# A recommender kernel: three tiles of a fifth table scanned, thirteen copied row by row, scan and ending rearranged

## The diff under test

The scan covers a fifth table (21) for its first three tiles, and 13 tiles of it are copied row by row instead of 9, so 67 scans instead of 64 and 368 gathers instead of 375. At the start the small loads stand on other queues, the row numbers are computed in fewer steps, the first mask is made from a bank of its own, the low parts of slices 2 to 6 alternate between two PSUM banks, TensorE multiplies a slice's high parts before it waits for the low ones, and the index arithmetic of fields and copied rows stands between the low parts. In the last tile of a table VectorE reads the second bank before the last slice's low parts. Behind the last scan the transposes alternate between two banks, each of the last four tiles has a bank of its own, to which its earlier sums are carried by a matmul with the identity, and its ReLU and its product with W2 follow at once.

```diff
-SCANS = [25, 24, 23, 22]
+
+SCANS = [25, 24, 23, 22, 21]
+LAST_TILES = 3
...
-SP_TILES, ACT_TILES = 6, 3
+SP_TILES, ACT_TILES = 8, 5
...
-SCAN_US, GROUP_US, GATHER_US, LEAD_US = 5.9, 1.35, 1.25, 13.0
+
+SCAN_US, GROUP_US, GATHER_US, SCAN_LEAD_US, GATHER_LEAD_US = 5.8, 1.3, 1.255, 9.0, 9.0
...
-    scan = [(a, t) for a in range(tables) for t in range(tiles)]
+    scan = [(a, t) for a in range(tables) for t in range(tiles if a < tables - 1 else LAST_TILES)]
...
-    copy_beside = [n for n in range(MASKS + 1, len(scan) - 8) if (n + 1) % tiles]
     frees = {a * tiles + tiles - 1 for a in range(tables - 1)}
+    copy_beside = [n for n in range(MASKS, len(scan) - 6) if n not in frees]
...
-    finish_behind = {j: [q for q in range(quads) if q != last_quad and max(closes[q] + 1, left[0]) == j] for j in left}
-    finished = [(q * TOGETHER, TOGETHER) for j in left for q in finish_behind[j]]
-    finished += [(last_quad * TOGETHER + t, 1) for t in range(TOGETHER)]
+    finish_behind = {j: [q for q in range(quads) if min(max(closes[q] + 1, left[0]), alone[0] - 1) == j] for j in left}
+    finished = [(q * TOGETHER, TOGETHER) for j in left for q in finish_behind[j] if q != last_quad]
+    finished += [(jobs[j][1], 1) for j in alone]
     assert sum(count for _, count in finished) == tiles
+    assert max(closes) < alone[0] and len(alone) == len(others) + 1
...
+        def spread_of(m):
+            return h_ps[0] if m == 0 else spread_ps
...
+        def half_home(i, h):
+
+            return spread_ps if 2 <= i < SLICES and h == 1 else xt_ps
+
+        def turned_in(j):
+
+            return pick_ps[0] if j in left and (j - left[0]) % 2 else xt_ps
+
+        def sum_of(j):
+
+            if j not in alone:
+                return h_ps[jobs[j][1] // TOGETHER]
+            return ([pick_ps[1]] + [h_ps[q] for q in others])[alone.index(j)]
+
+
+        sums = table[0][:, :TOGETHER * P]
...
+            sp.dma_start(numbers[:], scan_numbers).then_inc(numbers_loaded, DMA_INC)
+            sp.dma_start(eye[:], ident).then_inc(eye_loaded, DMA_INC)
...
-                if i == LOADS - 1:
+                if i == SLICES - 1:
...
-                dve.wait_ge(ids_spread, max(m + 1, MASKS))
+                dve.wait_ge(ids_spread, 1 if m == 0 else max(m + 1, MASKS))
...
+            dve.wait_ge(numbers_loaded, DMA_INC)
+            nc.vector.scalar_tensor_tensor(out=held[:], in0=numbers[:, REACH:REACH + 1].broadcast_to([P, SLICES]), scalar=SLICES / REACH,
+                                           in1=numbers[:, :SLICES], op0=ALU.mult, op1=ALU.add).then_inc(scan_step, 1)
+            middle_of = (REACH - 1) / 2
+            nc.vector.tensor_scalar(middle[:], numbers[:, :REACH], middle_of, None, ALU.subtract).then_inc(scan_step, 1)
+
+
             dve.wait_ge(fields_loaded, DMA_INC)
-            wrapped(field_ids[:], wrap_fields[:], sparse_vocab, 2)
-            nc.vector.tensor_scalar(field_rows[:], wrap_fields[:], 0.0, float(sparse_vocab - 1), ALU.max, ALU.min).then_inc(field_rows_ready, 1)
-
-
-            nc.vector.tensor_scalar(wanted[:], wrap_fields[:, :, lowest:], 0.0, float(sparse_vocab - 1), ALU.max, ALU.min).then_inc(scan_step, 1)
-            dve.wait_ge(scan_step, 1)
-            nc.vector.tensor_scalar(reach_a[:], wanted[:], (REACH - 1) / 2, 1.0 / REACH, ALU.subtract, ALU.mult).then_inc(scan_step, 1)
-            dve.wait_ge(scan_step, 2)
-            nc.vector.tensor_scalar(reach_b[:], reach_a[:], MAGIC, None, ALU.add).then_inc(scan_step, 1)
+            scanned_ids = field_ids[:, :, lowest:]
+            nc.vector.tensor_scalar(near[:], scanned_ids, 0.0, float(sparse_vocab), ALU.is_lt, ALU.mult).then_inc(scan_step, 1)
             dve.wait_ge(scan_step, 3)
-            nc.vector.tensor_scalar(reach_f[:], reach_b[:], MAGIC, None, ALU.subtract).then_inc(scan_step, 1)
+            nc.vector.scalar_tensor_tensor(out=near[:], in0=near[:], scalar=middle_of, in1=scanned_ids,
+                                           op0=ALU.subtract, op1=ALU.add).then_inc(scan_step, 1)
             dve.wait_ge(scan_step, 4)
-            nc.vector.tensor_copy(reach_of[:], reach_f[:]).then_inc(scan_ready, 1)
-
-            dve.wait_ge(consts_loaded, 2 * DMA_INC)
-            nc.vector.tensor_scalar(held_first[:], numbers[:, REACH:REACH + 1], SLICES / REACH, None, ALU.mult).then_inc(scan_step, 1)
+            nc.vector.tensor_scalar(near[:], near[:], -middle_of, sparse_vocab - 1 - middle_of, ALU.max, ALU.min).then_inc(scan_step, 1)
             dve.wait_ge(scan_step, 5)
-            nc.vector.tensor_scalar(held[:], numbers[:, :SLICES], held_first[:, 0:1], None, ALU.add).then_inc(scan_step, 1)
+            nc.vector.tensor_scalar(reach_b[:], near[:], 1.0 / REACH, MAGIC, ALU.mult, ALU.add).then_inc(scan_step, 1)
             dve.wait_ge(scan_step, 6)
+            nc.vector.tensor_scalar(reach_of[:], reach_b[:], MAGIC, None, ALU.subtract).then_inc(scan_ready, 1)
             masks(0)
             low_part(0, 0)
+            masks(1)
             low_part(0, 1)
-            masks(1)
             masks(2)
             low_part(1, 0)
+            masks(3)
             low_part(1, 1)
-            masks(3)
-            for i in range(2, SLICES):
-                low_part(i, 0)
-                low_part(i, 1)
-            nc.vector.scalar_tensor_tensor(out=within[:], in0=reach_f[:], scalar=-float(REACH), in1=wanted[:],
+            low_part(2, 0)
+            low_part(2, 1)
...
+            low_part(5, 0)
+
+            dve.wait_ge(single_ids_loaded, DMA_INC)
+            nc.vector.tensor_scalar(single_rows[:], single_ids[:], 0.0, float(sparse_vocab), ALU.is_lt, ALU.mult).then_inc(single_step, 1)
+            low_part(5, 1)
+            dve.wait_ge(single_step, 1)
+            nc.vector.tensor_tensor(single_rows[:], single_rows[:], single_ids[:], ALU.add).then_inc(single_step, 1)
+            low_part(6, 0)
+            dve.wait_ge(single_step, 2)
+            nc.vector.tensor_scalar(single_rows[:], single_rows[:], 0.0, float(sparse_vocab - 1), ALU.max, ALU.min).then_inc(single_step, 1)
+            low_part(6, 1)
+            dve.wait_ge(single_step, 3)
+            nc.vector.tensor_scalar(single_at[:], single_rows[:], float(single_first), float(row_bytes), ALU.add, ALU.mult).then_inc(single_step, 1)
...
-                    select(n - 1, 1)
+                    if n - 1 not in frees:
+                        select(n - 1, 1)
                     add_up(n - 1)
                     if n + 1 < len(scan):
                         masks(n + 1)
                 if n in frees:
+
+                    i, last = split_at[n]
                     select(n, 0)
-                    for i in split_at[n]:
-                        low_part(i, 0)
-                        low_part(i, 1)
+                    low_part(i, 0)
+                    low_part(i, 1)
+                    select(n, 1)
+                    low_part(last, 0)
+                    low_part(last, 1)
...
                 for h in range(2):
-                    if i > 0 or h > 0:
-
-                        act.wait_ge(low_ready, 2 * i + h)
-                    nc.scalar.copy(xt_ps[:, :half], table[i % LOADS][:, h * half:(h + 1) * half]).then_inc(half_copied, 1)
+                    before = [2 * m + g + 1 for m in range(i + 1) for g in range(2) if (m, g) < (i, h) and half_home(m, g) is half_home(i, h)]
+                    if before:
+
+                        act.wait_ge(low_ready, before[-1])
+                    elif half_home(i, h) is spread_ps:
+
+                        act.wait_ge(mask_ready, MASKS)
+                    nc.scalar.copy(half_home(i, h)[:, :half], table[i % LOADS][:, h * half:(h + 1) * half]).then_inc(half_copied, 1)
...
-                nc.scalar.copy(xt[j % 2][:, :size], xt_ps[:, :size]).then_inc(moved, 1)
-
-            def relu(first, count, behind):
-                q, at = first // TOGETHER, first % TOGETHER * P
+                nc.scalar.copy(xt[j % 2][:, :size], turned_in(j)[:, :size]).then_inc(moved, 1)
+
+            def relu(j, first, count):
+
                 act.wait_ge(head_loaded, 3 * DMA_INC)
-                act.wait_ge(multiplied, behind + 1)
-                nc.scalar.activation(relu_h[:, first * P:(first + count) * P], h_ps[q][:, at:at + count * P], ACT.Relu,
+                act.wait_ge(multiplied, j + 1)
+                nc.scalar.activation(relu_h[:, first * P:(first + count) * P], sum_of(j)[:, :count * P], ACT.Relu,
                                      bias=b1_col[:, 0:1]).then_inc(relu_ready, 1)
...
             for j in left:
                 move(j)
                 for q in finish_behind[j]:
-                    relu(q * TOGETHER, TOGETHER, closes[q])
-            for first, count in finished[-TOGETHER:]:
-                relu(first, count, left[-1])
+                    if q == last_quad:
+                        act.wait_ge(multiplied, closes[q] + 1)
+                        nc.scalar.copy(sums, h_ps[q][:]).then_inc(sums_moved, 1)
+                    else:
```

(184 more changed lines are left out.)

11 lines of the change are left out of this document (2 added, 9 removed).

## What the kernel has to compute

```python
# 2048 samples; user and item tables 125000 x 64, 26 sparse tables of 12500 x 64, float32
ue = user_emb[user_ids]
ie = item_emb[item_ids]
se = vmap(lambda t, idx: t[idx], in_axes=(0, 1), out_axes=1)(sparse_tables, sparse_features)
concat = concatenate([ue, ie, se.reshape(B, -1)], axis=-1)      # 2048 x 1792
h = relu(concat @ W1 + b1)                                      # hidden 128
y = sigmoid(h @ W2 + b2)
```

## Where the time went without the edit

| | |
|---|---|
| time, median of 3 | 485.42 us (485.23 to 486.04) |
| profiled execution | 485.32 us, its span 483.4 us |
| PE busy | 455.8 us (94%) |
| POOL busy | 356.7 us (74%) |
| DVE busy | 290.9 us (60%) |
| ACT busy | 90.0 us (19%) |
| chain that ended last | PE 48%, POOL 32%, issue 12%, DVE 3%, DMA 2% |
| granted TensorE clock | full in nearly all slices, 0.75 over the last 20 us |
| one scan mask on DVE (L366, mean) | 1080 ns |
| one addition on DVE (L386, mean) | 1085 ns |
| four DVE operations on the copied rows' numbers | 43.67 to 47.28 us |

### One profiled run, no edit

One profiled execution on the slowest core, in us unless ns is written; L12 is line 12 of the kernel. 1 busy time (PEld: TensorE's weight loads), 2 busy tenths in 40 slices (PEclk: granted clock), 3 DMA queues, 4 the chain that ended last, 5 costly groups with the idle time before them and its releaser, 6 DMA issues.

```text
span 483.4 us, 9460 instructions
## 1 busy us (share of the span) xinstructions
PE 455.8 (94%) x2230; PEld 393.9 (81%) x2230; DVE 290.9 (60%) x331; ACT 90.0 (19%) x154; POOL 356.7 (74%) x380
## 2 busy tenths in 40 slices
PE   0997999999899999999899999999899999999974
PEld 0886888898788888888788888889788888888843
DVE  3679767566745765665665666666674655465400
ACT  3622022121300221221300221201300000000041
POOL 5777777777777777777777777777777777777771
PEclk9999999999999999999999999999999999999996
DMA  8863344344423343433344443324333333333541
GB/s 220 189 175 26 29 64 67 28 65 68 66 28 66 67 57 37 65 67 33 64 65 67 28 67 65 67 28 65 29 28 29 29 29 27 28 28 27 25 28 12
DMA packets 21922, 27.26 MB, mean 56 GB/s; under 512 B 10245, under 2 KB 12293, under 8 KB 21866
## 3 DMA queue, kind: packets, MB, share of 16 engines
q0 software_dynamic: 12000, 12.31, 30.8%
q1 hardware_dynamic: 8522, 13.94, 10.1%
q10 hardware_dynamic: 1344, 0.39, 0.4%
HBM read 26.61 MB, written 0.01 MB: 55 GB/s over the span
## 4 chain that ended last, share of the span: by engine, by line
PE 48%; POOL 32%; issue 12%; DVE 3%; DMA 2%; ACT 1%; POOLq 0%; ACTq 0%; DVEq 0%
PE pick_ps L558 37%; POOL x L318 28%; PE h_ps L620 5%; POOL x_kept L318 4%; PE h_ps L558 3%; PE xt_ps L609 2%; DMA field_ids<-n_r_sparse_features_dram 1%; DVE picked L378 1%; DVE low L357 1%; ACT xt_ps L498 1%; DMA x_kept<-L_rec_sparse_tables_dram,field_rows 1%; PE spread_ps L551 1%; DVE x_kept L386 0%; PE spread_ps L629 0%; ACT high L491 0%
## 5 line engine op out<-in xcount | busy, mean ns | idle before, releaser
L318 POOL DMA_INDIRECT x<-L_rec_sparse_tables_dram,field_rows x320 | 303.2, 947 | 97.6 <-issue 97.0
L558 PE MATMUL pick_ps<-high,mask 128*128 128x448 f32 x868 | 323.4, 373 | 10.2 <-DVE picked L378 6.8
L558 PE MATMUL pick_ps<-low,mask 128*128 128x448 f32 x868 | 317.3, 366 | 0.0
L378 DVE TENSOR_TENSOR picked<-pick_ps,one_hot 128x448 f32<-128x448 f32 x124 | 116.4, 942 | 140.0 <-PE pick_ps L558 138.7
L558 PEld LDWEIGHTS pick_ps<-high,mask 128*128 128x128 f32 x868 | 163.3, 188 | 25.9 <-DVE low L357 5.6
L558 PEld LDWEIGHTS pick_ps<-low,mask 128*128 128x128 f32 x868 | 163.6, 188 | 11.7
L506 ACT COPY xt<-xt_ps 128x512 f32<-128x512 f32 (+1 forms) x59 | 33.3, 564 | 327.4 <-PE xt_ps L609 327.4
L386 DVE TENSOR_REDUCE x_kept<-picked 128x64 f32<-128x896 f32 x64 | 69.3, 1085 | 2.1
L366 DVE TENSOR_TENSOR mask<-spread_ps,held 128x896 fp32r<-128x896 f32 x64 | 69.1, 1080 | 1.0 <-PE spread_ps L551 1.0
L620 PE MATMUL h_ps<-xt,w 128*128 128x512 f32 (+1 forms) x118 | 61.6, 604 | 3.4 <-ACT xt L506 3.4
L357 DVE TENSOR_TENSOR low<-xt_ps,high 128x448 fp32r<-128x448 f32 x56 | 34.7, 619 | 20.5 <-ACT xt_ps L498 20.5
(11 more groups left out here) (37 smaller groups left out, 68.5 us busy)
## 6 DMA issues: line engine op xcount, KB each, us to landing
x_kept<-L_rec_sparse_tables_dram SPq DMA_DIRECT2D x768, 0.2 KB
table<-L_rec_sparse_tables_dram SPq DMA_DIRECT2D x28, 392.0 KB
x_kept<-L_rec_sparse_tables_dram ACTq DMA_DIRECT2D x384, 0.2 KB
x<-L_rec_sparse_tables_dram,field_rows POOLq DMA_INDIRECT x320, 3.3
w<-in_L_rec_W_dram SPq DMA_DIRECT2D x1, 896.0 KB, 10.4
table<-L_rec_sparse_tables_dram SPq DMA_DIRECT2D x16, 52.5 KB
table<-L_rec_sparse_tables_dram SPq DMA_DIRECT2D x12, 56.0 KB
x_kept<-L_rec_sparse_tables_dram,field_rows POOLq DMA_INDIRECT x23, 3.4
```

What stands on the lines that cost most here:

```text
L318: nc.gpsimd.indirect_dma_start(out=to, out_offset=None, in_=source, in_offset=bass.IndirectOffsetOnAxis(ap=rows, axis=0), element_offset=o ...
L378: nc.vector.tensor_tensor(picked[n % 2][:, :, s].rearrange("p e s -> p s e"), banks_of(n)[k][:, :half].rearrange("p (s e) -> p s e", e=emb ...
L558: mm = nc.tensor.matmul(banks_of(n)[b][:, :half], mask[n % MASKS][:, k, :], part[i % PARTS][:, b * half:(b + 1) * half], start=(k == 0 and ...
```

## Measured

The edit cost 3.2% of the run time.

The changed kernel takes 501.43 us (median of 4, 500.05 to 502.78) against 485.73 us (485.23 to 486.2) for the one before: a ratio of 1.0323, interval 1.0291 to 1.0356. It is slower, by 15.7 us, and 10.9 us above the top of the forecast range.

The account below looks back on a forecast made before the run. TensorE and its tail were taken as the bound: scans ending at 469.1 us plus some 16.5 us of tail gave a 485.6 us span, the time some 2 us above, hedged to 486.4 us, range 481.5 to 490.5.

Parts of the forecast that it names:

- The limit moves from GpSimd to TensorE: End of the kernel: seven gathers fewer bring GpSimd's last landing to 468.2 us, before TensorE's scans end at 469.1 us.
- floor of 475 us: End of the kernel: the lowest figure, 475 us, if GpSimd rather than TensorE stayed the end.
- The end of the scans: TensorE's last scan: 458 + 17.2 - 2 - 1.8 - 3.7 + 1.4 = 469.1 us.
- three scans at 5.74 us: TensorE's added scans of the fifth table: 5.74 us for one alone, 17.2 us added in all.
- The gains until the sixth tile's scan: Early part of TensorE's work: 2 us saved at the start, 1.8 us for the copied rows' arithmetic.
- The gains at the tables' ends: TensorE's waits for VectorE's picking total 6.8 us; 3.7 us of them come back.
- one job more between the scans: Between TensorE's scans: one more job fits in, adding 1.4 us before the scans end.
- The ending: From the scans' end to the span's end: TensorE's tail takes some 16.5 us.
- left groups with ReLUs and heads: In the tail behind the last scan: the left quads and heads take about 6 us.
- carrying over: In the tail, before the last four tiles: carrying their earlier sums to their own banks takes 1 us.
- four tiles: In the tail: the last four tiles in turn, at about 1.2 us each.
- Same or faster as the strongest other side: Whole kernel: full 4 us start gain, hidden left quads, 15 us tail, 483 us; chances faster 0.33, same 0.17.

## Review

### Why the prediction was wrong

**The main cause.** The forecast was 486.4 us, at most 490.5, and the changed kernel took 501.43. The change gives SyncE 1024 rows to copy one by one instead of 768, and I did not price them. SyncE issues a row in 0.38 to 0.40 us, and these instructions stand in no busy share. It ended at 476.7 us (before at 435.9), 3.6 us after TensorE had stopped for tiles 8 to 11 of table 21. With one tile less copied by SyncE, the same instructions on TensorE and one gather more, the kernel took 489.46 us: so 12.0 us of the loss (15.7 us) hang on those 128 rows. In the profiles the stop is 4.7 us of it, and 7.3 us are TensorE's clock: after the stop it had granted clock 0.50 to the end, and the same ending took 21.2 us instead of 13.9. With TensorE kept at work through the stop, by 40 matmuls whose result nobody reads, the same ending took 16.8 us and the kernel 499.23 us, although the ending began 3.0 us later.

The Trainium skill, page "TensorE: Matmul & The Clock Gate", section "What's actually happening", says that a TensorE left idle is clocked at 1.2 GHz and a busy one at 2.4 GHz. On the two levels the traces agree: 1.00 before the stop, 0.50 after it, and two matmuls by W1 at 0.86 and 1.71 us. On the busy one they do not: from 478 to 484 us the row shows TensorE busy for 6.00 of 6.00 us, and the clock is 0.50.

**The limit moves from GpSimd to TensorE: right.** I forecast that after seven gathers fewer GpSimd would no longer set the end. (The floor of 475 us that I named for GpSimd is a span, 468.2 + 6.5; the time would be some 2 us above it.) Its last gather started at 463.3 us instead of 473.1. With nine tiles copied instead of twelve, so with three gathers more, the kernel stayed at 489.38 against 489.46 us.

**The end of the scans: right, in part by errors that cancel.** The forecast was 469.1 us, measured 468.4. Its terms: three scans at 5.74 us, 17.2, as forecast. The gains until the sixth tile's scan were put at 3.8 us (2 at the start, 1.8 for the copied rows' arithmetic) and were 3.1 (it starts at 45.24 instead of 48.33): 2.1 at the start (the first three tiles' scans end at 30.3 instead of 32.4), 1.0 for the rest. The gains at the tables' ends, put at 3.7, were 5.1: from there to the scans' end it is 423.1 us against 409.6, that is 13.5 more, and 17.2 + 1.4 (one job more between the scans) - 13.5 is 5.1. TensorE's waits for VectorE's picking fell from 6.8 to 0.9 us over the span. The first matmul alone does come 4.3 us earlier, but masks at 1.08 us each held the third tile back until 12.2 us, as forecast.

**The ending: the step that failed.** From the end of the scans to the end of the span I put 16.5 us (its terms add up to 16.8); it was 499.1 - 468.4 = 30.7. The step summed the work of TensorE, ScalarE and VectorE at the full clock and left out that the groups of four tiles left for behind the last scan need rows that SyncE still had to copy. With SyncE copying seven tiles (12 in all) the ending took 18.7 us (469.4 to 488.1), which shows how good the sum was without the stop: last pick 2.0 (put at 2), left groups with ReLUs and heads 7.7 (put at about 6), carrying over 1.0 (put at 1), four tiles 4.7 (put at 4.8), the last head, sigmoid and store 3.3 (put at 3). Mainly the left groups were 1.7 us too small: the ReLU of the last group, 0.70 us, and its head, 1.05, come one after the other in the chain, and the carrying over has to wait behind them. That the four tiles came out right was luck in part: 1.2 us each rested on a row of four ReLUs together, while one tile costs its ReLU, its product with W2 and the next tile's product with W1 in turn, 0.38, 0.38 and 0.34 us, and 0.13 between them.

**Same or faster as the strongest other side: not borne out.** Even without the stop the kernel stays at a ratio of 1.0096, interval 1.0071 to 1.012, above the one before: 17.2 us of scans against some 8 us gained in front of and between them, and an ending of 18.7 us that starts only when the scans end. With four tables scanned and nine tiles copied as before, the new start and ending gave 484.97 against 484.79 us for the kernel before. The kernel that differs from this one by the three scans, with three gathers fewer and fewer jobs left for the end, took 489.38 us: some 4 us go with the scans, which is the rest of the loss. Without the scans what the new start and ending save on TensorE brought no time: its scans end at 447.6 us, and it then waits twice for 4.3 us, once for a gather by the profile. That was shown for both together; what each is worth alone was not tried.

The Trainium skill, page "DMA: Bandwidth & Descriptors", section "Issuing engines are not separate DMA queues", says that issuing from several engines saves only the sequencer's time, which is usually small beside the DMA. Here it adds up: with rows of 256 bytes, 1024 issues at about 0.4 us are more than 400 us of SyncE, and they held TensorE up while the core's 16 DMA engines were busy for a share of only 0.42 from 100 to 440 us.

### What to carry to other kernels

Before work is moved to an engine that "only" issues DMAs, count its instructions times the spacing that the trace shows and compare the sum with the span: its busy share won't tell, but its first and last issue and its waits do. Count too what stands behind its last wait for another engine: with 128 rows fewer SyncE ended only 11.0 us earlier, as 144 rows were still left behind its last load of a slice. When two engines are balanced against each other, look for the third that supplies both. Here a short stop of TensorE shortly before the end was paid twice, 4.7 us as the stop and 7.3 us as the lower clock of everything behind it.

### What the runs showed of the hardware

- A row copy of 256 bytes whose address comes from a register takes 0.228 us as an instruction of SyncE (median of 1024), but 0.38 us a row over a group of 32 rows (12.09 us) and 0.40 over the last 160 (64.45 us), with the loads of the registers between them.
- Behind the stop the granted clock did not come back: it was 0.50 from 478 us to the end at 499.1, though TensorE had work again and the stretch from 478 to 484 shows it busy for 6.00 of 6.00 us.
- The clock falls without a stop too. With the stop filled by 40 matmuls it fell at 486 us, 5 us behind the transpose that had waited, though TensorE was busy for 1.95 of the 2.00 us before. With one tile less for SyncE it fell at 485 us, 11 us behind that transpose. What makes the difference the runs do not show.
